# Narrow-head attentions of a two-block transformer rewritten: dense projections, heads placed by DMA, one flat order of work

### What is the reference?

```python
def mha(q, k, v):                       # 16 heads of 8
    qh = q.reshape(B, Sq, 16, 8).transpose(0, 2, 1, 3)   # kh, vh alike
    scores = jnp.einsum('bhqd,bhkd->bhqk', qh, kh) / math.sqrt(8)
    attn = jax.nn.softmax(scores, axis=-1)
    out = jnp.einsum('bhqk,bhkd->bqhd', attn, vh)
    return out.reshape(B, Sq, 128)
q, k, v = jnp.split(x @ w_qkv + b_qkv, 3, axis=-1)
x = layer_norm(x + mha(q, k, v) @ w_so + b_so, ln_g, ln_b)
qc, kc, vc = x @ w_q + b_q, y @ w_k + b_k, y @ w_v + b_v      # y: 77 rows
x = layer_norm(x + mha(qc, kc, vc) @ w_co + b_co, ln_g, ln_b)
h = relu(relu(x @ w1 + b1) @ w2 + b2)
x = layer_norm(x + h @ w3 + b3, ln_g, ln_b)
```

### Which lines change?

Both narrow attentions become one flat list of parts with their lags, which every engine walks in full. Q, K and V are projected once a batch from dense weights. Q and K are split in a high and a low part, and the sync queue places each head's eight rows three times in its slot by DMA (48 copies for each placement). Keys carry ones in two rows of the slot, which meet the maxima in Q. The self-attention's turned scores take the 32 rows of one head; its scores go in pairs of two heads into two banks, which one reduction reads. The cross-attention's scores take four heads in one product of 312 columns. The inverted sums are multiplied in where the output is turned. All smaller results share one bank in turn. The turned maxima go through a copy by ScalarE and are added to Q on GpSimd, in place of one addition on VectorE. The context's keys and values are projected once. The output projection and the normalisation of a batch stand in the steps of the next, and the end of the self-attention is braided with the start of the cross-attention.

The removed lines are those of the functions for turned phases shown above; the diff's core is its new lines.

```diff
+SELF_STEP = """S0@0 T10@2 T11@2 M@1 {0}
+    S1@0 T12@2 T13@2 MT@1 QM@1 {1}
+    S2@0 T14@2 T15@2 PV2@2 {2}
+    S3@0 T0@1 T1@1 {3}
+    S4@0 T2@1 T3@1 PV3@2 OC@2 {4}
+    S5@0 T4@1 T5@1 {5}
+    S6@0 T6@1 T7@1 PV0@1 OT@2 ON@2 {6}
+    S7@0 T8@1 T9@1 PV1@1 {7}"""
+SELF_BATCH = [
+    {1: "NM0@1 NM1@1 XT@1 HT@1", 2: "KEEP@1"},
+    {3: "QP@-1 QE@-1 QF@-1", 5: "KP@-1 KE@-1 KF@-1 QL@-1", 7: "KL@-1 QD@-1 KD@-1"},
+    {0: "AT@1 AC@1", 3: "VP@-1 VE@-1", 5: "Y@1 U@1", 7: "BS0@1"},
+    {1: "BS1@1", 2: "BA@1 RS@1", 4: "NM0@1 NM1@1", 6: "XT@1 HT@1 KEEP@1"},
+]
...
+CROSS_STEP = """S0@0 T0@2 {0} T1@2 PV@3 OC@3 {1} S1@0 MT@1 QM@1 {2} T2@2 T3@2 OT@3 ON@3 {3} M@0"""
+CROSS_BATCH = [
+    {0: "QP@-1 QE@-1 QF@-1", 1: "BA@2 RS@2", 2: "NM0@2 NM1@2"},
+    {0: "QL@-1 QD@-1 XT@2 HT@2", 2: "KEEP@2"},
+    {},
+    {0: "AT@1 AC@1", 2: "Y@1 U@1", 3: "BS0@1 BS1@1"},
+]
...
+        score_bank_pair = [ctx.enter_context(nc.psum_tensor(f"score_pair{i}", [P, 2, 512], F32)) for i in range(2)]
+        score_bank = [score_bank_pair[i // 2][:, i % 2, :] for i in range(4)]
...
+        q_top = sb("q_top", [P, 2, S], F32R)
+        q_max = [q_top[:, i, :] for i in range(2)]
+        v_own = pt_sb[:, :, :].rearrange("p (a c) n -> p a c n", a=2)
...
+            for kind, i, n in NARROW:
+                if kind == "QD":
+                    sp_place_q(sp, i)
+                if kind == "KD":
+                    sp_place_k(sp, i)
+                if kind == "XD":
+                    sp_place_ctx(sp, i)
...
+        def sp_place_q(sp, bb):
+
+            sp.wait_ge(fills_ready, 1)
+            if bb >= 1:
+                for g in range(NG):
+                    sp.wait_ge(q_placed[g], 16 * NG * DUP * bb)
+            if bb >= 2:
+                sp.wait_ge(qm_ready, NO["QM"][NG * (bb - 1) - 1, 0])
+            sp.wait_ge(q_high, bb + 1)
+            sp.wait_ge(q_low, bb + 1)
+            for g in range(NG):
+                for j in range(NG):
+                    for r, i in enumerate((1, 2, 1)):
+                        sp.dma_start(q_st[slot_rows(j, r), bb % 2, g, :].bitcast(F32), q_dense[i][head_rows_of(g, j), :]).then_inc(q_placed[g], 16)
+
+        def sp_place_k(sp, bb):
+
+            sp.wait_ge(fills_ready, 2)
+            if bb >= 1:
+                for g in range(NG):
+                    sp.wait_ge(k_placed[g], 16 * NG * DUP * bb)
+            if bb >= 2:
+                sp.wait_ge(turned_full, NO["T"][NG * (bb - 1) - 1, 15])
+            sp.wait_ge(k_high, bb + 1)
+            sp.wait_ge(k_low, bb + 1)
+            for g in range(NG):
+                for j in range(NG):
+                    for r, i in enumerate((1, 1, 2)):
+                        sp.dma_start(k_st[slot_rows(j, r), bb % 2, g, :].bitcast(F32), k_dense[i][head_rows_of(g, j), :]).then_inc(k_placed[g], 16)
+
...
+        def sp_place_ctx(sp, i):
+
+            if i == B + 1:
+                sp.wait_ge(ctx_kv_split, 3)
+            else:
+                sp.wait_ge(ctx_k_placed, 16 * NG * NG * DUP * X_NO[i])
+                cross_k_free(sp, i)
+            if i < B + 3:
+                sp.wait_ge(cross_fill, X_NO[i] + 1)
+            for g in range(NG):
+                for j in range(NG):
+                    for r, part in enumerate((1, 1, 2)):
+                        sp.dma_start(k_cross[i - B][slot_rows(j, r), g, j, 0:SC].bitcast(F32),
+                                     ctx_k[head_rows_of(g, j), part, (i - B) * SC:(i - B + 1) * SC]).then_inc(ctx_k_placed, 16)
...
+        def pool_narrow(pool, kind, i, n):
+            if kind == "QL":
+                pool_split(pool, q_whole, q_high, q_dense[2], q_dense[1], q_dense[0], q_low, i)
+            if kind == "KL":
+                pool_split(pool, k_whole, k_high, k_dense[2], k_dense[1], k_dense[0], k_low, i)
+            if kind == "M":
+                last = ("S", i, 7) if i < G_SELF else ("S", i, 1)
+                pool.wait_ge(top_ready, NO["S"][last[1:]])
+                wait(pool, misc_full, MISC_FULL.get(("MT", i - 1), 0))
+                src = nmax[:, i % 2, :].rearrange("p (t h) -> p t h", t=QT)
+                high, low = (top_cols[:, :, :, MAX_ROW + c] for c in range(2))
+                nc.gpsimd.tensor_copy(high.bitcast(F32R), src).then_inc(top_split, 1)
+                pool.wait_ge(top_split, 2 * i + 1)
+                nc.gpsimd.tensor_tensor(low, src, high, ALU.subtract).then_inc(top_split, 1)
+            if kind == "QM":
+                pool.wait_ge(top_copied, i + 1)
+                if i >= 2:
+                    pool.wait_ge(turned_full, NO["T"][i - 2, 15 if i - 2 < G_SELF else 3])
+                nc.gpsimd.tensor_tensor(q_max[i % 2], q_st[:, i // NG % 2, i % NG, :].bitcast(F32), top_sb, ALU.add).then_inc(qm_ready, 1)
+            if kind == "XF":
+                cross_k_free(pool, i)
+                rows = bcast(head_rows[:, :].rearrange("p (g j k) -> p g j k", g=1, k=1), [P, NG, NG, SCE])
+                keys = bcast(key_rows[:, 0:1].rearrange("p (g j k) -> p g j k", g=1, j=1), [P, NG, NG, SCE])
+                nc.gpsimd.tensor_tensor(k_cross[i - B], rows, keys, ALU.mult).then_inc(cross_fill, 1)
+            if kind == "RS":
+                pool_rstd(pool, 4 + i // B, i % B)
+            if kind == "KEEP":
+                pool_keep(pool, 4 + i // B, i % B)
+
...
+        def misc_fill(pe, kind, i):
+
+            n = MISC_FULL[kind, i]
+            if n == 1:
+                pe.wait_ge(f_done, B * NF)
+            else:
+                misc_read(pe, *MISC[n - 2])
+
+        def misc_read(pe, kind, i):
+            if kind == "QP":
+                pe.wait_ge(q_high, i + 1)
+                pe.wait_ge(q_whole, i + 1)
...
+            if kind == "S":
+                no = NO["S"][i, n]
+                if g == 0 and n == 0 and not own:
+                    pe.wait_ge(ctx_k_placed, 16 * NG * NG * DUP * (X_NO[i // NG] + 1))
+                if n == 0:
+                    pe.wait_ge(q_placed[g], 16 * NG * DUP * (i // NG + 1))
+                    if own:
+                        pe.wait_ge(k_placed[g], 16 * NG * DUP * (i // NG + 1))
+                if no <= 2:
+                    pe.wait_ge(x_upd, upd(3) + B)
+                    pe.wait_ge(hT_ready, trn(3) + B)
+                wait(pe, top_ready, no - 2)
+                for u in range(2):
+                    if own:
+                        tile, h = n // 2, 2 * (n % 2) + u
+                        r = slice(h * PITCH1, (h + 1) * PITCH1)
+                        last = nc.tensor.matmul(score_pair[(no - 1) % 2][:, u, :], q_st[r, a, g, tile * P:(tile + 1) * P],
+                                                k_st[r, a, g, :], start=True, stop=True)
+                    else:
+                        tile = 2 * n + u
+                        last = nc.tensor.matmul(score_pair[(no - 1) % 2][:, u, 0:NG * SCE], q_st[:, a, g, tile * P:(tile + 1) * P],
+                                                k_cross[b][:, g, :, :].rearrange("p j k -> p (j k)"),
+                                                start=True, stop=True)
+                last.then_inc(scores_full, 1)
+            if kind == "MT":
+                misc_fill(pe, kind, i)
+                pe.wait_ge(top_split, 2 * i + 2)
+                for q in range(QT):
+                    last = nc.tensor.transpose(proj_bank[:, q * P:(q + 1) * P], rexp[:, q, :], ident[:, :])
+                last.then_inc(misc_full, 1)
+            if kind == "T":
+                no = NO["T"][i, n]
+                if n == 0:
+                    pe.wait_ge(qm_ready, NO["QM"][i, 0])
+                if no <= 2:
+                    pe.wait_ge(gelu_done, B * NF)
+                wait(pe, exp_ready, no - 2)
+                dst = pt_bank[(no - 1) % 2]
+                if own:
+                    c, h = n // NG, n % NG
+                    r = slice(h * PITCH1, (h + 1) * PITCH1)
+                    last = nc.tensor.matmul(dst[:, :], k_st[r, a, g, c * P:(c + 1) * P], q_max[i % 2][r, :],
+                                            start=True, stop=True)
                 else:
+                    last = nc.tensor.matmul(dst[0:SC, :], k_cross[b][:, g, n, 0:SC],
+                                            q_max[i % 2], start=True, stop=True)
+                last.then_inc(turned_full, 1)
+            if kind == "PV":
+                chunks = QT if own else 1
+                if n == 0:
+                    wait(pe, out_copied, i)
+                    if i == 0:
+                        pe.wait_ge(f_done, B * NF)
+                if n == 0 and own and g == 0:
+                    pe.wait_ge(v_own_ready, i // NG + 1)
+                pe.wait_ge(exp_ready, NO["T"][i, NG * n + NG - 1])
+                for h in range(NG):
+                    r = slice(h * PITCH1, (h + 1) * PITCH1)
+                    at = (NO["T"][i, NG * n + h] - 1) % 16
+                    keys = P if own else SC
+                    rc = slice(g * P + h * PITCH1, g * P + (h + 1) * PITCH1)
```

(202 more changed lines are left out.)

571 lines of the change are left out of this document (225 added, 346 removed), and 4 rows, old and new, of the table att.

### What does the profiler show before the change?

The page is one execution under the profiler, slowest core; times in us unless marked ns, Lnnn a source line. Parts: engine busy times, 40 slices in busy tenths (PEclk is TensorE's granted clock), DMA queues, the critical chain, the costliest instruction groups (busy, mean ns, idle before and its releaser), DMA issues.

```text
span 1481.8 us, 23809 instructions
## 1 busy us (share of the span) xinstructions
PE 1345.2 (91%) x7284; PEld 840.8 (57%) x7284; DVE 880.5 (59%) x1748; ACT 802.1 (54%) x1675; POOL 329.9 (22%) x296
## 2 busy tenths in 40 slices
PE   3889899899899998999998979999999987998897
PEld 1556556556565577666667544444444455666454
DVE  4677777777777744666663343666666653666111
ACT  2677777777777731444440324666666544773221
POOL 3000000000000021111122331333333344444211
PEclk8999999999999997999999975999999997999899
DMA  3100100100001401222210000000000002220000
GB/s 85 38 26 25 37 25 25 37 25 31 31 25 37 36 10 64 75 76 76 82 57 4 4 27 15 24 25 25 25 25 25 9 17 85 67 65 1 0 15 15
DMA packets 101226, 51.69 MB, mean 35 GB/s; under 512 B 49056, under 2 KB 87968, under 8 KB 101185
## 3 DMA queue, kind: packets, MB, share of 16 engines
q1 hardware_dynamic: 99920, 47.50, 11.2%
q0 software_dynamic: 1264, 3.66, 0.8%
HBM read 17.64 MB, written 1.05 MB: 13 GB/s over the span
## 4 chain that ended last, share of the span: by engine, by line
PE 78%; issue 9%; DVE 6%; ACT 2%; POOL 2%; SPq 1%; DMA 1%; DVEq 0%; POOLq 0%; ACTq 0%
PE score_bank L682 12%; PE out_bank L707 10%; PE score_bank L808 8%; PE pt_bank L693 8%; PE pt_bank L829 7%; PE score_bank L923 6%; PE out_bank L841 5%; PE proj_bank L760 3%; PE proj_bank L656 2%; PE score_bank L648 2%; PE proj_bank L661 2%; PE proj_bank L648 2%; DVE q_lo L1244 2%; PE pt_bank L817 1%; ACT q_lo L1058 1%
## 5 line engine op out<-in xcount | busy, mean ns | idle before, releaser
L1336 DVE TENSOR_REDUCE nmax<-score_bank 128x1 f32<-128x512 f32 (+1 forms) x320 | 196.6, 645 | 129.1 <-PE score_bank L808 127.4
L1183 ACT ACTIVATE arena<-pt_bank 128x512 f32<-128x512 f32 (+1 forms) x320 | 182.6, 596 | 116.9 <-PE pt_bank L829 112.7
L1272 DVE TENSOR_REDUCE nmax<-score_bank 128x1 f32<-128x512 f32 (+1 forms) x320 | 202.0, 640 | 64.5 <-PE score_bank L682 61.2
L510 POOL TENSOR_TENSOR rexp<-rden,ones 128x512 f32<-128x512 f32 x64 | 67.9, 1061 | 645.9 <-DVE rden L1286 490.8
L693 PE MATMUL pt_bank<-ident,arena 128*128 128x128 f32 (+1 forms) x1280 | 189.7, 275 | 0.6 <-ACT pt_sb L1107 0.6
L693 PEld LDWEIGHTS pt_bank<-ident,arena 128*128 128x128 f32 (+1 forms) x1280 | 155.0, 142 | 57.4 <-issue 33.0
L1095 ACT ACTIVATE arena<-score_bank,nmax 128x512 f32<-128x512 f32 x256 | 174.8, 685 | 5.1 <-DVE nmax L1272 3.5
L707 PE MATMUL out_bank<-pt_sb,v_sb 128*64 128x512 f32 (+1 forms) x640 | 152.1, 603 | 1.0 <-DVE arena L1302 1.0
L829 PE MATMUL pt_bank<-q_lo,k_turn 128*128 128x512 f32 (+1 forms) x320 | 145.4, 487 | 1.8 <-ACT arena L1183 0.9
L1107 ACT COPY pt_sb<-pt_bank 128x512 f32<-128x512 f32 (+1 forms) x160 | 93.6, 585 | 94.7 <-PE pt_bank L693 94.6
L1293 DVE COPY pt_sb<-pt_bank 128x512 f32<-128x512 f32 (+1 forms) x160 | 109.1, 682 | 55.4 <-PE pt_bank L693 55.3
(11 more groups left out here) (161 smaller groups left out, 2144.5 us busy)
## 6 DMA issues: line engine op xcount, KB each, us to landing
h_st<-hT SPq DMA_DIRECT2D x96, 256.0 KB, 2.3
wq_st<-in_L_xattn_wq SPq DMA_DIRECT2D x64, 64.0 KB, 1.9
wk_st<-in_L_xattn_wk SPq DMA_DIRECT2D x32, 64.0 KB, 1.9
wv_st<-in_L_xattn_wv SPq DMA_DIRECT2D x32, 64.0 KB, 2.0
wk_st<-in_L_xattn_wk SPq DMA_DIRECT2D x32, 48.0 KB, 1.9
wv_st<-in_L_xattn_wv SPq DMA_DIRECT2D x32, 48.0 KB, 1.9
c_st<-ctxT SPq DMA_DIRECT2D x48, 29.2 KB, 2.0
x<-in_x SPq DMA_DIRECT2D x4, 256.0 KB, 3.9
```

Source lines behind the costliest of these rows:

```text
L1183: nc.scalar.activation(exps[0:ph.kp, c, h, :], pt_bank[n % 2][0:ph.kp, :], ACT.Exp).then_inc(ph.exp_done, 1)
L1272: nc.vector.reduce_max(nmax[:, a, n * u:(n + 1) * u], src, AX.X, negate=True).then_inc(ph.rowmax, 1)
L1336: nc.vector.reduce_max(nmax[:, a, n * u:(n + 1) * u], src, AX.X, negate=True).then_inc(ph.rowmax, 1)
```

### How fast was the old version?

| what | us |
|---|---|
| median of 3 runs | 1484.4 (1477.95 to 1488.17) |
| the profiled execution, its time | 1483.5 |
| its span | 1481.8 |
| TensorE busy | 1345.2 |
| VectorE busy | 880.5 |
| ScalarE busy | 802.1 |
| GpSimd busy | 329.9 |

### Did it help?

The edit cost 6.5% of the run time.

The change made the kernel slower: 1578.7 us median (1571.95 to 1589.92, 4 runs) against 1484.7 us, a ratio of 1.0647 with a 95% interval of 1.0570 to 1.0723. The profiled execution has a span of 1580.9 us. TensorE, VectorE and ScalarE are all busy for a shorter time than before (1213.9, 816.9 and 742.0 us), so the added time is waiting.

What follows compares the result with a forecast made beforehand. TensorE's limit was to move to ScalarE (some 11.6 us) and VectorE (11 us), with 14 us a self-attention step. The sum 513 - 366 - 17 - 10 = 120 us less gave 1366 us predicted, range 1310 to 1428 us.

Steps and rivals of the forecast that it cites:

- the cost of a copy: Copies placing heads in 32-row slots, 48 for each placement, 768 in all, were taken to start 0.35 us apart.
- The exposed start: Ahead of the first narrow score 60 placing copies stand exposed, 21 us, so that score starts about 17 us later.
- The allowance for late placements: In the cross-attention, 10 us were allowed for heads' rows placed late.
- The strongest way to the other side: Sync queue at 0.7 us a copy: 768 take 538 us from 866 us on, time about 1540 us; slower had chance 0.05.
- The steps of the engines: Self-attention 14 us a step, 16 steps 224 us against about 320 before; cross-attention 6 us a step, 96 us.
- the sum of the prediction: From first narrow score to last feed-forward: 513 - 366 - 17 - 10 = 120 us less.
- the braided part: Where the self-attention's end and the cross-attention's start are braided, 36 us were taken.
- the end: After the attention steps, 10 us were taken at the end, within the 366 us in all.

### Why was the prediction wrong?

The main cause of the slower kernel is the rate at which the sync queue starts the placing copies. There are 768 of them, 8 rows each, from one tile in SBUF to another, and each occupies the queue for 0.62 us and is followed by the next 0.67 us after its start. Sixteen placements of 48 copies keep the queue at work from 888.7 to 1446.4 us but for 36 us, and the scores wait for it; the first score of the cross-attention alone waited 34 us for rows of the context's keys. With two copies in three left out, and every engine's work kept, the kernel took 1376.7 us instead of 1578.7, and its last feed-forward started 206 us earlier. With the same bytes sent in 1024 copies it took 1744.3 us, 0.65 us for each copy added.

- **The failed step: the cost of a copy.** The prediction took 0.35 us for each copy that places a head's rows, from tiny bias loads of 8 rows (301 ns each, eleven gaps in 3.8 us). Those came from DRAM. The kernel before had nearer rows as well: its copies of biases from one tile to another (128 rows, 2 KB in all) took 588 to 605 ns of the queue each. With 512 of the 768 copies replaced by loads of 8 rows of 2 KB from DRAM, these took 0.42 us apiece beside 0.69 for a copy, and the kernel 1465.1 us in one run. So of the 0.32 us by which a copy was under-sized (0.67 less 0.35), some 0.07 go with what sets those loads apart from the bias loads, their size above all, and some 0.25 with what sets a copy apart from a load. That may be the memory of the source or the pattern of the rows, which that run changed together. The row of the bias copies in the kernel before:

```profile
L348 SPq DMA_DIRECT2D bias_st<-qkb x32: 588/601/605, 775.4 to 1329.7; - x32
```

- **The exposed start.** 60 copies ahead of the first narrow score were put at 21 us and a delay of 17. They took 42 us, and the score started at 930.9 instead of 872.1 us, 59 later. Of the 42 us by which this delay was short, some 21 are the cost of the copies and some 21 the start of the first copy, which came at 888.7 us, where the forecast's own numbers put it at about 868.
- **The allowance for late placements.** The prediction gave 10 us, in the cross-attention only. At 0.67 us a batch's 96 copies take 64 us, while its four steps last 55, and 48 copies for the context stand between two batches: after the first four steps TensorE stood still for 40 us. In the cross-attention each batch needs another 96 copies, 64 us, for four steps of about 7.3. Of the 206 us by which the last feed-forward came earlier with a third of the copies, 22 lie ahead of the first score, 77 in the self-attention, 34 in the wait before the first cross score and 73 behind it.
- **The rival was named and given too small a chance.** The strongest way to the other side was a copy at 0.7 us and a time of 1540 us, with a chance of 0.05 for slower. It came true, and its time was still 39 us short. It counted 768 copies in a row from 866 us; the queue started at 888.7 us, worked 0.67 us for each and waited 36 us on the way.
- **The steps of the engines: right for the self-attention, 20% short for the cross-attention.** 14 us a self-attention step was forecast. Where the copies were not late, four steps took 55 us in the kernel after the change, and sixteen took 225 us with a third of the copies. A reduction of two banks, put at 1.2 us, took 1.13. A cross step took 7.3 us rather than 6. With a third of the copies the last feed-forward started at 1277.6 us; the sum of the prediction gives 1265.5 (1385.5 less 120). That the two are 12 us apart is in part luck. The first score came 36 us after that of the kernel before, not 17, and the cross-attention took 114 us, not 96; against that, 31 us were measured where the forecast had 56 (36 for the braided part, 10 for the end, 10 for late placements). And 120 us less than 1484.4 is 1364, not 1366, which changes nothing.
- **The maxima's way over ScalarE and GpSimd** cost nothing that can be seen here: added by VectorE alone, with all copies, the kernel took 1586.3 us (ratio to before 1.0708, 1.0667 to 1.0750, against 1.0647, 1.0570 to 1.0723). With two copies in three left out, the same edit gave some 14 us by the ratios (0.9159, 0.9115 to 0.9202, against 0.9250, 0.9189 to 0.9310); its size is loose, and whether the shorter way or the clock gave it stays open.
- **The clock** was not in the sum. The granted clock of the changed stretch was 0.71 with all copies and 0.86 with a third. TensorE's busy time there was 346 us against 318, a difference of 28 us where the stretches differ by 206. From 986 to 1028 us, where TensorE stood still for 40 us, it was 0.54, near the lower of its two levels (1.2 GHz, 0.5 of full speed); in the two batches of steps that follow, once their rows were placed, it was 0.94, and there the four steps took 55.0 and 55.3 us, against 55.6 and 55.8 with a third of the copies. In the first four steps it was 0.68 against 0.77, and they took 5 us longer (55.3 against 50.3). So the low clock went with the waits, and the fed steps lost little by it. No run held the clock fixed, so its exact share stays open.

The Trainium skill, on the page "DMA: Bandwidth & Descriptors", section "Rules for kernel authors", advises to gather many small transfers into a large one, and says that under 64 KB mostly overhead is paid. The trace agrees, at the queue: 0.624 us for copies of 16 KB, of 8 KB and of 2.4 KB alike. Whether fewer, larger copies could fill the slots was not tried.

### What carries over to other kernels?

Before work is moved to many small DMAs, multiply their number by the queue time of one, taken from a row with the same kind of source, destination and shape, and lay the product beside the stretch that it must fit in, batch by batch. Busy shares of DMA engines say nothing of this: they stood at 0.10 in the stretch that the queue held up. And where TensorE's idle time is put down to "issue" while a queue's rows run without a gap, look at what the queue had to start before the data waited for.

### What did the runs show of the hardware?

- The time that a DMA occupied the sync queue did not follow its bytes. A plain copy of 8 rows from tile to tile in SBUF took 0.624 us with 2.4, 8 or 16 KB; a load of 8 rows of 2 KB from DRAM 0.423 us (median), one of 8 rows of 16 bytes 0.301 us. Nor does the memory of the source settle it alone. In the kernel before, loads from DRAM that spread weights in pieces of 8 columns (48 or 64 KB) took 0.43 to 1.58 us, and copies of 128 rows from tile to tile (48 or 64 KB) 0.46 to 0.63 us. What in the pattern decides was not tried.
- Matmuls on different 32-row groups ran at the same time. In the timeline of the kernel after, two scores and two turned scores, each on its own 32 of the 128 rows, start together, and the next products, of another shape, start 0.44 us later. Before the change the turned scores took all 128 rows, and one started 0.42 us after a score of 32 rows:

```profile
1054.40 0.50 PE L975 MATMUL score_pair<-k_turn,split 32*128 32x512 f32 x2
1054.40 0.50 PE L1000 MATMUL pt_bank<-q_top,k_turn 32*128 32x512 f32 x2
1054.84 1.07 PE L1021 MATMUL out_bank<-arena,pt_sb 128*32 128x512 f32 x8
```

```profile
1023.30 0.50 PE L808 MATMUL score_bank<-k_hi,q_hi 32*128 32x512 f32 x1
1023.72 0.50 PE L829 MATMUL pt_bank<-q_lo,k_turn 128*128 128x512 f32 x1
```

The first fence is of the kernel after, the second of the kernel before. The Trainium skill says on the page "TensorEngine Tiling (Array Packing)", section "Key Properties", that different tiles can work in parallel and that a change of the tiling mode drains the engine. Both traces agree with it: in these starts, and in the kernel before, where four scores on the same 32 rows in a row took 1.19 us together, the last of them 0.5, so that they started 0.23 us apart.
